# A transformer block with routed experts: the first batch's output projection inside the last attention group

**Trace summary.** The page is one execution under the profiler, slowest core; times in us unless marked ns, Lnnn a source line. Parts: engine busy times, 40 slices in busy tenths (PEclk is TensorE's granted clock), DMA queues, the critical chain, the costliest instruction groups (busy, mean ns, idle before and its releaser), DMA issues. The chain is left out here.

```text
span 1064.4 us, 21631 instructions
## 1 busy us (share of the span) xinstructions
PE 940.9 (88%) x7730; PEld 391.1 (37%) x7730; DVE 885.7 (83%) x1212; ACT 716.0 (67%) x1542; POOL 412.8 (39%) x532
## 2 busy tenths in 40 slices
PE   3877734699999999999999999999999989999988
PEld 1434321223343333434433444334333423233257
DVE  6999867999989988788879777977798779986686
ACT  3545310188878867786777777876787778879952
POOL 3877828666500131213441334132212054435510
PEclk8898865599999999999999999999999999999999
DMA  9655623120110034324441543055415222112113
GB/s 326 217 204 198 218 90 102 31 79 2 51 51 2 17 86 131 99 64 147 131 120 40 151 140 111 22 160 140 119 42 130 83 78 56 46 37 61 51 54 121
DMA packets 82274, 106.62 MB, mean 100 GB/s; under 512 B 10192, under 2 KB 59256, under 8 KB 81144
## 3 DMA queue, kind: packets, MB, share of 16 engines
q1 hardware_dynamic: 75640, 87.40, 26.0%
q0 software_dynamic: 6528, 17.83, 6.3%
HBM read 67.37 MB, written 37.50 MB: 99 GB/s over the span
## 5 line engine op out<-in xcount | busy, mean ns | idle before, releaser
L1251 DVE TENSOR_REDUCE blk<-psP 128x2 f32<-128x1024 f32 (+2 forms) x576 | 638.6, 1160 | 100.2 <-PE psP L1409 47.5
L1195 ACT ACTIVATE probs<-psS 128x512 f32<-128x512 f32 (+3 forms) x1280 | 587.9, 541 | 194.7 <-PE psS L1447 177.6
L1447 PE MATMUL psS<-Qs,Ks 50*128 50x512 f16 (+3 forms) x1280 | 321.6, 354 | 14.4 <-ACT probs L1195 8.9
L1406 PE MATMUL psP<-Ks,Qs 48*128 48x512 f16 (+3 forms) x1280 | 285.7, 365 | 40.4 <-DVE blk L1251 20.8
L1499 PE MATMUL psO<-probs,Vs 128*32 128x512 f32 (+3 forms) x2560 | 303.1, 549 | 4.4 <-POOL probs L1105 3.4
L1105 POOL TENSOR_SCALAR_AFFINE_SELECT probs<-probs 128x512 f32<-128x512 f32 x128 | 81.6, 638 | 321.6 <-ACT probs L1195 313.8
L1447 PEld LDWEIGHTS psS<-Qs,Ks 50*128 50x128 f16 x1280 | 93.1, 94 | 243.0 <-ACT probs L1195 147.0
L1406 PEld LDWEIGHTS psP<-Ks,Qs 48*128 48x128 f16 x1280 | 75.6, 95 | 157.8 <-DVE blk L1251 103.5
L1128 POOL DMA_INDIRECT xn<-norm_scratch,ids x72 | 68.5, 951 | 127.0 <-PE psP L1461 114.9
L1409 PE MATMUL psP<-later,eye 64*128 64x128 bf16 x1024 | 91.3, 223 | 0.0
L1499 PEld LDWEIGHTS psO<-probs,Vs 128*32 128x32 f32 x2560 | 51.9, 108 | 87.5 <-issue 70.8
(11 more groups left out here) (170 smaller groups left out, 749.1 us busy)
## 6 DMA issues: line engine op xcount, KB each, us to landing
xn<-we_scratch SPq DMA_DIRECT2D x72, 256.0 KB
expert_scratch<-xn SPq DMA_DIRECT2D x36, 256.0 KB
v_scratch<-vst SPq DMA_DIRECT2D x8, 1024.0 KB, 3.9
qk_scratch<-part SPq DMA_DIRECT2D x32, 256.0 KB, 2.7
Vs<-v_scratch SPq DMA_DIRECT2D x16, 512.0 KB, 4.8
Ks<-qk_scratch SPq DMA_DIRECT2D x96, 64.0 KB
Qs<-qk_scratch SPq DMA_DIRECT2D x96, 64.0 KB, 2.3
acc<-x SPq DMA_DIRECT2D x8, 512.0 KB, 9.1
```

Source lines behind the costliest of these rows:

```text
L1195: nc.scalar.activation(probs[u % NPR][:, h, q0:CH], psS[:, n % SB, q0:CH], ACT.Exp, scale=exp_scale).then_inc(s_read[n % SB], 1)
L1251: nc.vector.tensor_reduce(out, src, AX.X, ALU.max).then_inc(item_ok[slot], 1)
L1406: ins = pe.matmul(psP[:, slot, at:at + w], Qs[r][rows, qt // CT, p, t * P:(t + 1) * P], Ks[r][rows, kc, p, 0:w], start=True, stop=True)
L1447: pe.matmul(psS[:, n % SB, q0:CH], Ks[r][rows, kt // CT, p, kt % CT * P:(kt % CT + 1) * P], Qs[r][rows, c, p, q0:CH], start=True, stop=Tru ...
```

**Starting point.**

- median of three runs: 1068.99 us (1068.07 to 1069.62)
- profiled execution, its own time: 1066.42 us
- its span: 1064.4 us
- busy, TensorE / VectorE / ScalarE / GpSimd: 940.9 / 885.7 / 716.0 / 412.8 us
- granted clock of TensorE, mean: 0.941 of full speed
- output stage: first transpose, end of the last add: 1025.15, 1061.06 us

**Task.**

```python
xn = layernorm(x)
Q, K, V = heads(xn @ Wqkv);  Q, K = rope(Q), rope(K)
attn = softmax(where(causal, Q @ K.T * 16**-0.5, -inf)) @ V
y = attn.reshape(B, N, D) @ Wout + bout
p, sel = top_k(softmax(xn @ gate_w.T + gate_b), 2)      # null gates get weight 0
w = p * (sel < 8) / sum(p * (sel < 8))
moe = sum_over_two(w * (xn @ expert_w[sel] + expert_b[sel]))
out = x + y + moe
```

**Change tried.** Two letters are new in the last group's string: `t` transposes two tiles of the first batch's attention result into `psP`, and VectorE copies them to `oT`; `w` projects one of these tiles with `wo` into `psP`, and VectorE adds it to `acc`. There are eight `t` and sixteen `w`. The string of the last group is a new one as a whole. The output stage projects tiles 16 to 31 only, with the second expert's add still for all 32, and stores pieces of both batches in turn. The buffer `c9_b` is gone; `ge` takes its part.

```diff
             "last": (
-                    "10s10ssmspss010s1ss10ss01sps01ss01ps10ssps0s11ss0sps10s1sps0s10spss01sss1s0sps01ss0ps1s01ss01ssp"
-                    "ss01ss10ssspss100s1spmssppsssps0s10ss1ss01sspsss1pss01sss0s1s0spssspssps0sss1ss01spssspsssp0s11s"
-                    "0sssspssspssos0s1sp0s1spssspmssspsssssssspsspsspsossspssspssspssssssspsssssspsspppoo"),
+                    "10s01sstssms10s01sps0s10s1sps01ssp01ss01sps0ss10ss1sps01ss0p1ss01sps0s1sss01sps01ss10sps01spsss0"
+                    "1pss01ss01sspss01s10pssmspss1sps0sswss01swsss0p1ssstp0s1s0sp1ssswsswsss0sps10ssps1stssspss01s1pss"
+                    "0spwssswsssts10spsss1pp0s01sspsswossspmsswtssspssspssswsswsstppsssowsswssspossstpssspsswsswtsssp"
+                    "ssswssppppwo"),
...
+            done = [x for i in range(TT // 2) for x in (("t", i), ("w", 2 * i), ("w", 2 * i + 1))]
...
                 for t in range(TILES):
+                    if t in projected:
+                        slot, count = projected[t]
+                        dve.wait_ge(item_ok[slot], ONE + count + 1)
                     nc.vector.scalar_tensor_tensor(out=acc[:, t, :], in0=xn[:, t, :], scalar=wsel[:, 0, t:t + 1],
                                                    in1=acc[:, t, :], op0=ALU.mult, op1=ALU.add).then_inc(added, 1)
...
+                    elif item[0] == "t":
+                        nc.vector.tensor_copy(oT[item[1] % 2][:, :, :, :].rearrange("p t k n -> p (t k n)"),
+                                              psP[:, slot, 0:CH]).then_inc(item_ok[slot], 1)
+                    elif item[0] == "w":
+                        t = item[1]
+                        dve.wait_ge(bout_ok, ONE + TILES)
+                        if n > rest:
+                            dve.wait_ge(added, ONE + t + 1)
+                        nc.vector.tensor_tensor(acc[:, t, :], psP[:, slot, 0:D], acc[:, t, :], ALU.add
+                                                ).then_inc(item_ok[slot], 1)
+                        projected[t] = slot, uses(g, n)
...
+            def turn_o(i, slot):
+                for n in range(2):
+                    for k in range(KC):
+                        at = (KC * n + k) * P
+                        ins = pe.transpose(psP[:, slot, at:at + P], on[:, k, 2 * i + n, :], identf[:, :])
+                ins.then_inc(item_ps[slot], HALVES)
+
+            def project_o(t, slot):
+                pe.wait_ge(wo_in, ONE + 16)
+                pe.sem_inc(carrier, 1)
+                for k in range(KC):
+                    ins = pe.matmul(psP[:, slot, 0:D], oT[t // 2 % 2][:, t % 2, k, :], wo[:, k, :],
+                                    start=(k == 0), stop=(k == KC - 1))
                 ins.then_inc(item_ps[slot], HALVES)
...
+                        elif x[0] == "t":
+                            turned_at = n
+                            turn_o(x[1], slot)
+                        elif x[0] == "w":
+                            pe.wait_ge(item_ok[slot_of(turned_at)], ONE + uses(g, turned_at) + 1)
+                            project_o(x[1], slot)
...
-            for c in range(TILES // CT):
-                sp.wait_ge(o_add, CT * (c + 1))
+            for c in (n // 2 + n % 2 * CHUNKS for n in range(TILES // CT)):
+                if c < TT // CT:
+                    sp.wait_ge(y_add, 2 * CT * (c + 1) - 1)
+                else:
+                    sp.wait_ge(o_add, CT * (c + 1) - TT)
...
-            for t in range(TILES):
+            def add_second(t):
                 nc.vector.scalar_tensor_tensor(out=acc[:, t, :], in0=second(t), scalar=wsel[:, 1, t:t + 1],
                                                in1=acc[:, t, :], op0=ALU.mult, op1=ALU.add).then_inc(y_add, 1)
-                dve.wait_ge(o_ps, t + 1)
-                dve.wait_ge(y_add, t + 1)
+            for i in range(TT):
+                add_second(i)
+                add_second(TT + i)
+                t = TT + i
+                dve.wait_ge(o_ps, i + 1)
+                dve.wait_ge(y_add, 2 * (i + 1))
                 nc.vector.tensor_tensor(acc[:, t, :], ps[:, t % 4, 0:D], acc[:, t, :], ALU.add).then_inc(o_add, 1)
```

More of the change, by code:

```diff
@@ L797, in attend @@
         rs = sb("rs", [P, 2, CT, HG])
+        oT = [sb(f"oT{i}", [P, 2, KC, P]) for i in range(2)]
         gr_b = sb("gr_b", [P, TILES])
@@ L805, in attend @@
         listed, below = spare[:, 0:MTILES], spare[:, MTILES:2 * MTILES]
-        c9_b = sb("c9_b", [P, TILES, EXPERTS])
         SB = 3
@@ L911, in attend @@
             "last": (
-                    "10s10ssmspss010s1ss10ss01sps01ss01ps10ssps0s11ss0sps10s1sps0s10spss01sss1s0sps01ss0ps1s01ss01ssp"
-                    "ss01ss10ssspss100s1spmssppsssps0s10ss1ss01sspsss1pss01sss0s1s0spssspssps0sss1ss01spssspsssp0s11s"
-                    "0sssspssspssos0s1sp0s1spssspmssspsssssssspsspsspsossspssspssspssssssspsssssspsspppoo"),
+                    "10s01sstssms10s01sps0s10s1sps01ssp01ss01sps0ss10ss1sps01ss0p1ss01sps0s1sss01sps01ss10sps01spsss0"
+                    "1pss01ss01sspss01s10pssmspss1sps0sswss01swsss0p1ssstp0s1s0sp1ssswsswss0sps10ssps1stssspss01s1pss"
+                    "0spwssswsssts10spsss1pp0s01sspsswossspmsswtssspssspssswsswsstppsssowsswssspossstpssspsswsswtsssp"
+                    "ssswssppppwo"),
         }
@@ L941, in order_of @@
                     order.append(queue.pop(0))
+                elif x in "tw":
+                    order.append(done.pop(0))
                 elif x in "xyr":
@@ L959, in is_item @@
             x = order[at]
-            return x[0] in "moxyr" or x[0] == "q" and any(y[:-1] == x[:-1] for y in order[:at])
+            return x[0] in "moxyrtw" or x[0] == "q" and any(y[:-1] == x[:-1] for y in order[:at])
         lists = {kind: [x for at, x in enumerate(orders[kind]) if is_item(orders[kind], at)] for kind in KINDS}
@@ L1325, in weights @@
                 stepped()
-                step(nc.vector.tensor_tensor(c9_b[:, :, true], ge[:, :, true], gq_b[:, :, :], ALU.mult))
+                step(nc.vector.tensor_tensor(ge[:, :, true], ge[:, :, true], gq_b[:, :, :], ALU.mult))
                 stepped()
-                step(nc.vector.tensor_reduce(gr_b[:, :], c9_b[:, :, true], AX.X, ALU.add))
+                step(nc.vector.tensor_reduce(gr_b[:, :], ge[:, :, true], AX.X, ALU.add))
                 stepped()
@@ L1336, in weights @@
                 stepped()
-                step(nc.vector.tensor_tensor(c9_b[:, :, true], c9_b[:, :, true], over(gr_b[:, :], EXPERTS), ALU.mult))
+                step(nc.vector.tensor_tensor(ge[:, :, true], ge[:, :, true], over(gr_b[:, :], EXPERTS), ALU.mult))
                 stepped()
                 for i in range(2):
-                    step(nc.vector.tensor_tensor(gq_b[:, :, :], hot[i][:, :, true], c9_b[:, :, true], ALU.mult))
+                    step(nc.vector.tensor_tensor(gq_b[:, :, :], hot[i][:, :, true], ge[:, :, true], ALU.mult))
                     stepped()
@@ L1351, in add_first @@
                 for t in range(TILES):
+                    if t in projected:
+                        slot, count = projected[t]
+                        dve.wait_ge(item_ok[slot], ONE + count + 1)
                     nc.vector.scalar_tensor_tensor(out=acc[:, t, :], in0=xn[:, t, :], scalar=wsel[:, 0, t:t + 1],
                                                    in1=acc[:, t, :], op0=ALU.mult, op1=ALU.add).then_inc(added, 1)
+            projected = {}
             for g in range(GROUPS):
@@ L1581, in turn @@
             def turn(t):
-                if t >= 4:
-                    pe.wait_ge(t_ok, t - 3)
+                if t >= TT + 4:
+                    pe.wait_ge(t_ok, t - TT - 3)
                 for k in range(KC):
@@ L1587, in turn @@
                 ins.then_inc(t_ps, 1)
-            turn(0)
-            for t in range(TILES):
+            turn(TT)
+            for t in range(TT, TILES):
                 if t + 1 < TILES:
                     turn(t + 1)
-                pe.wait_ge(t_ok, t + 1)
-                if t >= 4:
-                    pe.wait_ge(o_add, t - 3)
+                pe.wait_ge(t_ok, t - TT + 1)
+                if t >= TT + 4:
+                    pe.wait_ge(o_add, t - TT - 3)
                 for k in range(KC):
@@ L1601, in _ @@
         def _(act):
[L1602 to L1606, removed]
+            for t in range(TT, TILES):
+                act.wait_ge(t_ps, t - TT + 1)
+                if t >= TT + 2:
+                    act.wait_ge(o_ps, t - TT - 1)
                 nc.scalar.copy(aT[t % 2][:, :, :].rearrange("p k n -> p (k n)"), psT[:, t % 4, 0:D]).then_inc(t_ok, 1)
```

**Estimate beforehand.** ScalarE's exponentials, then VectorE at the last group's end, then TensorE in the output stage bound the kernel; the change makes VectorE the limit there. Plus 19, plus 3, minus 11 gave plus 11: 1080 us, range 1069 to 1090.

**Outcome.** The edit cost 1.2% of the run time.

| | before | changed kernel |
|---|---|---|
| median | 1069.2 us (4 runs, 1068.07 to 1069.62) | 1083.39 us (4 runs, 1080.36 to 1085.43) |
| profiled execution, its own time | 1066.42 us | 1081.76 us |
| its span | 1064.4 us | 1079.7 us |
| busy, TensorE / VectorE / ScalarE / GpSimd | 940.9 / 885.7 / 716.0 / 412.8 us | 937.4 / 892.0 / 711.5 / 413.3 us |

The ratio is 1.0124, with a 95% interval of 1.0078 to 1.017: some 14 us, a bit over 1%, slower.

The account below looks back on a forecast made before the run.

Parts of the forecast that it names:

- TensorE's stall: Last group, after the last `m`: TensorE reaches the next `w` after about 6 us and stands still some 15.
- Behind the stall: Last group's end: 32 exponentials with eight `w` and three `t`, about 19 us, then 2.5 us of normalising.
- Ahead of the last `m`: Last group: seven `w` and four `t`, about 8 us of TensorE's time, should cost some 3 us.
- The output stage: Kernel's end: VectorE becomes the limit at about 1.35 us a tile; saves 12 us, stores give back 1.
- The strongest way to the other side: Last group's early work fits gaps, plus 14 us later, output stage saves 17: 1066 us; chance of faster 0.11.

Follow-up runs that it names:

- the first experiments: Changed kernel with first adds two at a time (1072.42 us), and changed kernel with `w` and `t` behind the last `m` moved to the end (1077.5 us).

**Why the prediction was right, and which sizes were off.**

The prediction was slower by 11 us, at 1080 us with a range of 1069 to 1090; measured were 1083.39 us against 1069.2 us, 14 us slower.

**Main cause: TensorE's stall of 16.8 us behind VectorE's block of work.** The prediction said that a `w` 11 scores behind the last `m` needs a buffer that VectorE frees only after the gate weights and all first adds, and that TensorE, which takes its letters in order, would get there after 6 us and stand still for some 15. It got there after 4.4 us and stood for 16.8. VectorE was at weights and first adds from 1006.02 to 1025.94 us, with a `w` and a `t` waiting in both buffers. That this is the cause, and not a coincidence in the trace, was shown by taking the block apart. With the 32 first adds taken out of the block, two ahead of each item behind the `m`, the stall was 5.7 us, 11.1 us shorter; the stretch from the `m` to the output stage became 10.3 us shorter, and the kernel took 1072.42 us (11 us under the 1083.39 us, which were measured in another set). With the gate weights also computed in small steps ahead of earlier items there was no stall and the kernel took 1062.92 us, 17.3 us less than the changed kernel beside it on the same chip (1080.24 us). Letters, TensorE work and VectorE work were the same in all of these. The Trainium skill, "PSUM — Partial Sum Buffer", section on engine and sequencer instructions, states that VectorE's queue is strictly first in, first out and that matmuls keep program order; this trace agrees, as a copy of 0.68 us waited behind 19.9 us of other work.

**Behind the stall: the term that was mis-sized.** The prediction gave 19 us for the 32 exponentials, eight `w` and three `t`, and 2.5 us for normalising, 21.5 together. It was 26.5 us (1027.06 to 1053.56). In the kernel without the stall the same letters took 24.6 us (1009.75 to 1034.33), so some 2 us were the half clock: the fp32 products of a `w` took 2.04 and 2.08 us instead of 1.03 to 1.13 until the clock was back, some 5 us after work began. The prediction had no term for it. The other 3 us go mostly to TensorE's own work, put too low, as far as the rows tell. The letters hold 30 exponentials, not 32, and they kept ScalarE busy for only 13.5 us. TensorE needed 10.8 us for the products of the `w` (some 2 of them by the half clock), 7.5 for those with V and 5.4 for the scores, 23.7 together without its transposes, and is shown busy nearly all the time from 1027 to 1051 us. With one of the two products of each `w` left out, 3.9 us less work behind the `m`, the kernel without the stall went from the `m` to the output stage in 2.0 us less, so TensorE sets part of the pace there; what sets the rest is not shown.

**Ahead of the last `m`.** Seven `w` and four `t`, about 8 us of work, were to cost 3 us. The last group took 4.1 us more from its first to its last `m`. The other letters were put in a new order too, and no run separates the two; with half of the products of the `w` left out the stretch was 1.4 us shorter.

**The output stage.** The prediction expected VectorE to become the limit at 1.35 us a tile, with a saving of 12 us less 1 us for the stores. The last adds follow each other every 1.32 us (1074.03 to 1075.35), where TensorE had set 1.1 us a tile. The adds of the stage were over after 22.2 us (the prediction had 23.6) instead of 35.9 (it had taken 35.4, TensorE's last product), and the end came 3.9 us behind the last add instead of 3.3: 13.1 us saved, where the prediction had 11.

**The sum.** +24.2 + 4.1 - 13.1 = +15.2 us between the two profiled spans, where the prediction had +19 + 3 - 11 = +11. Direction, mechanism and place were right. The stretch behind the `m` was put 5 us too small, the part ahead of it 1 us, and the saving of the output stage 2 us; the last offsets part of the other two, so the total missed by 4 us where its terms missed by 8 together.

**The strongest way to the other side,** an equal or faster kernel, did not come about: it had 14 us of ScalarE's pace behind the stall where 26.5 us passed to the output stage, nothing ahead of the `m` where 4.1 us were lost, and 17 us saved in the output stage where 13.1 were. But the kernel without a stall shows that the idea of the change was worth something: the move costs 4.2 us ahead of the `m` and 28.9 - 23.5 = 5.4 us behind it, and saves 13.1, together 3.5 us; the whole span is 3.9 us shorter than before, and the ratio of the times is 0.9937 (0.9902 to 0.9971). For 17 us of TensorE work moved into it, the last group grew by 10 us. With half of the products of the `w` left out, 6.9 us less of TensorE's work, the last group was 3.5 us shorter, so about half of such work is on the path and the rest fits into gaps.

One thing stays open. With the nine `w` and four `t` behind the last `m` moved to the end of the letters, there was no long stall, yet the kernel took 1077.5 us, with a clock of 0.62 to 0.78 over 14 us in the profiled execution. Before the fall TensorE had been busy for 4.00 of 5 us (1017 to 1022); but in the kernel before it was busy for 4.06 of 5 us (1002 to 1007) and kept the full clock. Why the clock fell in the one and not in the other is not shown.

**What to carry to other kernels.**

When work is slipped between other work through shared buffers that are filled and emptied in turn, look for the longest block that the emptying engine does on its own between two items. The filling engine gets two items ahead (one per buffer) and then stands for the rest of the block, however much both have to spare on average; take the block apart before putting items around it. A stall of TensorE can be paid a second time, in half clock after it: here some 2 us behind a stall of 16.8.

**What the runs showed of the hardware.**

- A rest of 5.7 us (with the first adds spread) cost TensorE about as much clock as one of 16.8 us: after both, two `w` in a row ran at half clock (2.04 and 2.07 us; 2.04 and 2.08 us), and full clock was back within 6 us.
- In the kernel with the `w` and `t` moved to the end the granted clock was 0.66 from 1022 to 1027 us and 0.62 from 1030 to 1038 us, though the profile shows no rest of TensorE over 1 us in the microseconds ahead. It shows TensorE busy for 7.26 of the 8 us at 0.62; but instructions take longer at half clock, so that share says little of its load. Ahead of the two falls it was busy for 4.00 of 5 us and for 1.89 of 3 us (1027 to 1030).
- In that profile one gather issued by GpSimd took 5.95 us, ending at 1031.36 us, 0.8 us after VectorE's first adds had ended (1030.54); the median of the other gathers was 0.95 us. The mask behind it could only start then. Its cause is not shown; it was seen in this one execution:

```profile
1025.41 5.95 POOL L1120 DMA_INDIRECT rest<-expert_scratch,idx  x1 [1.97 <-ACT probs L1200]
...
1031.38 0.64 POOL L1110 TENSOR_SCALAR_AFFINE_SELECT probs<-probs 128x512 f32<-128x512 f32 x1
```

- The kernel before took between 1063.41 and 1078.33 us in 18 runs on the chip of the first experiments, and between 1063.67 and 1078.67 us in 19 runs on the other, so that comparisons of a few microseconds rest on many runs, and differences of a stretch are best read inside the trace.
